# A GNN stack on one core: the first root product in three fp32r passes, and low parts in another order

## The diff under test

- The first root product takes `h1` and the root weight `w0[0]` in high and low parts and makes three fp32r passes per chunk, as the second convolution did (`loop` replaces `loop0` and `loop1`). ScalarE makes two more high halves of w0 and VectorE two more low halves, and VectorE makes the low part of the turned h1.
- The low halves of w0 are made in the order of the list `LOWS`. `low0(0, 0)` stands ahead of x1, `low0(0, 1)` ahead of the low parts of h1, and `low0(1, 1)` behind the low parts of the adjacency.
- `norm_row` (with the reciprocal ahead of it) and the low part of the second bias row move behind the last low half of w0 in VectorE's list.
- The high parts of `bias_hl` and `ev`, and the masking of `ev_hi` (from VectorE to ScalarE), stand ahead of `weighted(4)`, with the two new high halves.
- ScalarE instead of VectorE copies the second half of `t_sb`.
- x2 is made by one operation 512 wide instead of two 256 wide.

```diff
@@ -41,6 +41,9 @@
 ROWS = KEYS + 4128
 ARENA = ROWS + 12288
 
+LOWS = {"w0_lo": [(0, 0), (0, 1), (1, 0), (2, 0), (1, 1), (2, 1), (3, 0), (3, 1), (4, 0), (4, 1)],
+        "w1_lo": [(k, i) for k in range(BASES + 1) for i in range(2)]}
+
 NORM, W1, EK, EQ, IDXB, IDXM, S2, COMP, SMALLS = 0, 16, 32, 36, 40, 41, 42, 43, 51
 
 
@@ -94,8 +97,8 @@
         q_t = at("q_t", [P, 2, P], F32, KEYS + 3104)
 
         w0 = [tile(f"w0_{k}", 2 + k) for k in range(BASES + 1)]
-        w0_lo = [None] + [tile(f"w0_lo{k}", 2 + k, F32R) for k in range(1, BASES + 1)]
-        w0_hi = [None] + [tile(f"w0_hi{k}", 7 + k, F32R) for k in range(1, BASES + 1)]
+        w0_lo = [tile(f"w0_lo{k}", 2 + k, F32R) for k in range(BASES + 1)]
+        w0_hi = [tile(f"w0_hi{k}", 7 + k, F32R) for k in range(BASES + 1)]
         w1 = [tile(f"w1_{k}", k) for k in range(BASES + 1)]
         w1_lo = [tile(f"w1_lo{k}", k, F32R) for k in range(BASES + 1)]
         w1_hi = [tile(f"w1_hi{k}", slot, F32R) for k, slot in enumerate((12, 13, 7, 8, 9))]
@@ -103,7 +106,7 @@
         g_hl = at("g_hl", [P, 2, DC, BASES, P], F32R, PAIRS + 2 * TILE)
         adj_hl = at("adj_hl", [P, 2, 2, BASES, P], F32R, TYPES)
         h2_hl = at("h2_hl", [P, 2, D], F32R, TYPES + 8192)
-        h1_t = at("h1_t", [P, DC, P], F32, GATE_ROWS)
+        h1t_hl = at("h1t_hl", [P, 2, DC, P], F32R, GATE_ROWS)
         h2t_hl = at("h2t_hl", [P, 2, DC, P], F32R, ONES)
         h1_hl = at("h1_hl", [P, 2, D], F32R, KEYS)
         u_w = sb("u_w", [P, DC, RANK])
@@ -191,7 +194,7 @@
             pair_rows type_rows type_n_rows type_n_rows_v t_half t_used t0_taken t1_taken g_done g_taken s_done s_taken
             kq_done kq_taken kq_turned kq_t_ready qk_done v_done v_hi v_lo
             att_max prob_ready mass_ready mass_hi mass_rows p_turned p_t_hi p_t_lo mass_t_ready rows_hi rows_lo ev_hi ev_masked ev_split low_row_ready m_done x1_ready half1 var1 std1 rstd1 nmr_ready
-            h1_ready h1_hi h1_lo h1_turned h1_t_ready mix_done adj_hi adj_lo norm_cols_ready  adj_t_ready
+            h1_ready h1_hi h1_lo h1_turned h1t_hi h1t_lo mix_done adj_hi adj_lo norm_cols_ready  adj_t_ready
             w0_hi w0_lo loop0_used bases0_used agg0_done g0_hi g0_lo conv0_done
             h2_hi h2_lo h2_ready h2_turned h2t_hi h2t_lo w1_hi w1_lo agg1_done g1_hi g1_lo conv1_done
             deg_ready deg_std deg_inv norm_row_ready norm_turned norm_t_ready norm_turned2 norm_adj_ready
@@ -337,11 +340,16 @@
             act.copy(k_te[:, :, 0:P], ps_x[:, 0:2 * P].rearrange("p (c n) -> p c n", c=2)).then_inc(S["kq_t_ready"], 1)
             act.copy(flat(q_t[:]), ps_x[:, 2 * P:D]).then_inc(S["kq_t_ready"], 1)
             weighted(3)
-            weighted(4)
+            act.wait_ge(S["ld_rows"], 16)
+            act.copy(bias_hl[0][:, 0, :], bias_r[:, 0, :]).then_inc(S["rows_hi"], 1)
             act.wait_ge(S["ld_ev"], 16)
             act.copy(ev_hi[:], ev[:]).then_inc(S["ev_hi"], 1)
-            act.wait_ge(S["ld_rows"], 16)
-            act.copy(bias_hl[0][:, 0, :], bias_r[:, 0, :]).then_inc(S["rows_hi"], 1)
+            act.wait_ge(S["low_row_ready"], 1)
+            act.wait_ge(S["ev_hi"], 1)
+            act.activation(ev_hi[:], ev_hi[:].bitcast(F32), ACT.Copy, scale=low_row[:]).then_inc(S["ev_masked"], 1)
+            high0(0, 0)
+            high0(0, 1)
+            weighted(4)
             act.wait_ge(S["g_done"], 1)
             act.copy(gates_sb[0:GATES * DSTM, :], ps_g[0:GATES * DSTM, :]).then_inc(S["g_taken"], 1)
             high0(1, 0)
@@ -380,10 +388,12 @@
             high0(4, 0)
             for i in range(2):
                 act.wait_ge(S["h1_turned"], i + 1)
-                act.copy(flat(h1_t[:, 2 * i:2 * i + 2, :]), turn_banks[0][i][:, 0:HALF]).then_inc(S["h1_t_ready"], 1)
+                act.copy(flat(h1t_hl[:, 0, 2 * i:2 * i + 2, :]), turn_banks[0][i][:, 0:HALF]).then_inc(S["h1t_hi"], 1)
             high0(4, 1)
             act.wait_ge(S["t_half"], 1)
             act.copy(t_sb[:, 0, :], ps_t0[:]).then_inc(S["t0_taken"], 1)
+            act.wait_ge(S["t_used"], EC)
+            act.copy(t_sb[:, 1, :], ps_t1[:]).then_inc(S["t1_taken"], 1)
 
             for layer in range(2):
                 for k in range(3):
@@ -475,7 +485,7 @@
                 dve.tensor_tensor(flat(w_lo[:, c, :]), flat(w[:, c, :]), flat(w_hi[:, c, :]).bitcast(F32), ALU.subtract).then_inc(done, 1)
 
             def low0(k, i):
-                low_half(w0[k], w0_hi[k], w0_lo[k], S["w0_hi"], S["w0_lo"], k - 1, i)
+                low_half(w0[k], w0_hi[k], w0_lo[k], S["w0_hi"], S["w0_lo"], k, i)
 
             def low1(k, i):
                 low_half(w1[k], w1_hi[k], w1_lo[k], S["w1_hi"], S["w1_lo"], k, i)
@@ -542,9 +552,6 @@
                 dve.wait_ge(S["rows_hi"], k + 1)
                 dve.tensor_tensor(bias_hl[k][:, 1, :], bias_r[:, k, :], bias_hl[k][:, 0, :].bitcast(F32), ALU.subtract).then_inc(S["rows_lo"], 1)
 
-            dve.wait_ge(S["ev_hi"], 1)
-            dve.wait_ge(S["low_row_ready"], 1)
-            dve.tensor_scalar(ev_hi[:], ev_hi[:].bitcast(F32), low_row[:], None, ALU.mult).then_inc(S["ev_masked"], 1)
             rows_low(0)
             dve.wait_ge(S["ev_masked"], 1)
             dve.tensor_tensor(ev_hl[:], ev[:], ev_hi[:].bitcast(F32), ALU.subtract).then_inc(S["ev_split"], 1)
@@ -576,6 +583,7 @@
             dve.wait_ge(S["p_t_hi"], 1)
             dve.tensor_tensor(prob_t[:, 1, :], ps_x[:, 0:P], prob_t[:, 0, :].bitcast(F32), ALU.subtract).then_inc(S["p_t_lo"], 1)
             weighted_rows(10)
+            low0(0, 0)
             for i in range(2):
                 h = slice(i * HALF, (i + 1) * HALF)
                 dve.wait_ge(S["m_done"], 1)
@@ -593,24 +601,22 @@
             for c in range(11, EC):
                 weighted_rows(c)
             for i in range(2):
+                dve.wait_ge(S["h1t_hi"], i + 1)
+                dve.tensor_tensor(flat(h1t_hl[:, 1, 2 * i:2 * i + 2, :]), turn_banks[0][i][:, 0:HALF],
+                                  flat(h1t_hl[:, 0, 2 * i:2 * i + 2, :]).bitcast(F32), ALU.subtract).then_inc(S["h1t_lo"], 1)
+            low0(0, 1)
+            for i in range(2):
                 h = slice(i * HALF, (i + 1) * HALF)
                 dve.wait_ge(S["h1_hi"], i + 1)
                 dve.tensor_tensor(h1_hl[:, 1, h], h1[:, h], h1_hl[:, 0, h].bitcast(F32), ALU.subtract).then_inc(S["h1_lo"], 1)
-            dve.wait_ge(S["deg_std"], 1)
-            dve.reciprocal(deg[:, 2:3], deg[:, 1:2]).then_inc(S["deg_inv"], 1)
-            dve.wait_ge(S["deg_inv"], 1)
-            dve.tensor_scalar(norm_row[:], cnt_i[:], deg[:, 2:3], None, ALU.mult).then_inc(S["norm_row_ready"], 1)
-            rows_low(1)
             low0(1, 0)
-            low0(1, 1)
-            dve.wait_ge(S["t_used"], EC)
-            dve.tensor_copy(t_sb[:, 1, :], ps_t1[:]).then_inc(S["t1_taken"], 1)
             low0(2, 0)
             for layer in range(2):
                 for k in range(3):
                     dve.wait_ge(S["adj_hi"], 3 * layer + k + 1)
                     dve.tensor_tensor(adj_of(adj_hl[:, layer, 1, :, :], k), mixed_of(k, BASES * layer, BASES),
                                       adj_of(adj_hl[:, layer, 0, :, :].bitcast(F32), k), ALU.subtract).then_inc(S["adj_lo"], 1)
+            low0(1, 1)
             low0(2, 1)
             for c in range(DC):
                 dve.wait_ge(S["g0_hi"], c + 1)
@@ -620,6 +626,11 @@
             low0(3, 1)
             low0(4, 0)
             low0(4, 1)
+            dve.wait_ge(S["deg_std"], 1)
+            dve.reciprocal(deg[:, 2:3], deg[:, 1:2]).then_inc(S["deg_inv"], 1)
+            dve.wait_ge(S["deg_inv"], 1)
+            dve.tensor_scalar(norm_row[:], cnt_i[:], deg[:, 2:3], None, ALU.mult).then_inc(S["norm_row_ready"], 1)
+            rows_low(1)
             for k in range(2):
                 low1(k, 0)
                 low1(k, 1)
@@ -644,7 +655,10 @@
                 mean, low, x_ready, turned, t_ready = (("mean2", "cen2_low", "x2_ready", "cen2_turned", "cen2_t_ready"),
                                                        ("mean3", "cen3_low", "x3_ready", "cen3_turned", "cen3_t_ready"))[n]
                 dve.wait_ge(S[x_ready], 2)
-                dve.tensor_scalar(neg_mean[:, n:n + 1], tot[:, n, 0:1], tot[:, n, 1:2], -1.0 / D, ALU.add, ALU.mult).then_inc(S[mean], 1)
+                if n == 0:
+                    dve.tensor_scalar(neg_mean[:, 0:1], tot[:, 0, 0:1], -1.0 / D, None, ALU.mult).then_inc(S[mean], 1)
+                else:
+                    dve.tensor_scalar(neg_mean[:, 1:2], tot[:, 1, 0:1], tot[:, 1, 1:2], -1.0 / D, ALU.add, ALU.mult).then_inc(S[mean], 1)
                 dve.wait_ge(S[mean], 1)
                 dve.tensor_scalar(cen[:, 0:HALF], x[:, 0:HALF], neg_mean[:, n:n + 1], 0.0, ALU.add, ALU.max).then_inc(S[low], 1)
                 for i in range(2):
@@ -652,10 +666,8 @@
                     dve.tensor_copy(flat(cen_t[:, 2 * i:2 * i + 2, :]), cen_banks[i][:, 0:HALF]).then_inc(S[t_ready], 1)
 
```

(48 more changed lines are left out.)

## The computation

```python
edge_index = jnp.stack([src, dst])
h = jnp.maximum(_layernorm(x, axis=-1), 0.0)
x = x + attention(h, edge_index, edge_weight1, ...)        # A = softmax(...), A @ v plus edge terms
h = jnp.maximum(_layernorm(x, axis=-1), 0.0)
x = x + relational(h, src, dst, edge_type_8, ...)
...                                                        # low rank layer, then degree-normalised layer

def _rel_graph_conv(h, src, dst, etypes, norm, basis, comp, bias, loop_w, apply_relu):
    hb = jnp.einsum('nd,bdo->bno', h, basis)
    coef = comp[etypes]
    m = coef[:, 0, None] * hb[0][src]
    for b in range(1, basis.shape[0]):
        m = m + coef[:, b, None] * hb[b][src]
    m = m * norm[:, None]
    agg = jax.ops.segment_sum(m, dst, num_segments=n)
    out = agg + bias + h @ loop_w                          # h @ loop_w: the root product
    if apply_relu:
        out = jax.nn.relu(out)
    return out
# called twice: (basis0, loop0, relu), then (basis1, loop1, no relu)
```

## Where the time went without the edit

| | |
|---|---|
| median of 3 runs | 93.2 us (93.09 to 93.36) |
| the profiled execution's own time | 93.34 us |
| its span in the profile | 91.5 us |
| TensorE matmul busy | 87.0 us (95%), 393 instructions |
| VectorE busy | 63.8 us (70%), 155 instructions |
| ScalarE busy | 50.2 us (55%), 101 instructions |
| chain that ended last | PE 73%, DVE 17%, DMA 3%, ACT 3% |
| granted TensorE clock | full (2.4 GHz) in all 40 slices |

### Its profile

One profiled execution on the slowest core, in us unless ns is written; L12 is line 12 of the kernel. 1 busy time (PEld: TensorE's weight loads), 2 busy tenths in 40 slices (PEclk: granted clock), 3 DMA queues, 4 the chain that ended last, 5 costly groups with the idle time before them and its releaser, 6 DMA issues.

```text
span 91.5 us, 1192 instructions
## 1 busy us (share of the span) xinstructions
PE 87.0 (95%) x393; PEld 63.9 (70%) x393; DVE 63.8 (70%) x155; ACT 50.2 (55%) x101; POOL 8.1 (9%) x27
## 2 busy tenths in 40 slices
PE   5999999989999999999999999999999999999970
PEld 3684588755386888766788878588888876667830
DVE  0499999965956899976599999449998007245040
ACT  6049780398979599926399481279900005316200
POOL 6378300000000000000000000140000000000000
PEclk9999999999999999999999999999999999999999
DMA  2898999999999700000291069991000000000003
GB/s 29 242 336 277 404 396 387 387 387 388 272 335 380 267 26 0 0 0 0 43 366 56 0 190 399 377 358 51 0 0 0 7 0 0 0 0 0 0 0 115
DMA packets 8403, 14.82 MB, mean 162 GB/s; under 512 B 1159, under 2 KB 1415, under 8 KB 8398
## 3 DMA queue, kind: packets, MB, share of 16 engines
q1 hardware_dynamic: 8384, 14.73, 47.1%
q10 hardware_dynamic: 14, 0.02, 0.1%
HBM read 14.49 MB, written 0.26 MB: 161 GB/s over the span
## 4 chain that ended last, share of the span: by engine, by line
PE 73%; DVE 17%; DMA 3%; ACT 3%; issue 1%; DVEq 0%
PE ps_t L704 12%; DVE pair_oh L458 7%; PE ps_b L760 4%; PE ps_o L798 4%; DMA r<-in_x 3%; PE ps_s L913 2%; PE ps_o L857 2%; PE ps_s L682 2%; PE ps_o L856 2%; PE ps_a L844 2%; PE ps_o L858 2%; PE ps_a L845 2%; PE ps_a L857 2%; PE ps_a L856 2%; PE ps_o L849 2%; PE ps_o L845 2%
## 5 line engine op out<-in xcount | busy, mean ns | idle before, releaser
L475 DVE TENSOR_TENSOR w_lo<-w,w_hi 128x1024 fp32r<-128x1024 f32 x18 | 20.8, 1214 | 0.0
L309 ACT CAST w_hi<-w 128x1024 fp32r<-128x1024 f32 x18 | 17.9, 1064 | 0.0
L704 PE MATMUL ps_t<-pair_oh,type_n 128*128 128x512 f32 x64 | 16.5, 403 | 0.0
L704 PEld LDWEIGHTS ps_t<-pair_oh,type_n 128*128 128x128 f32 x64 | 11.7, 188 | 3.1 <-issue 0.6
L303 ACT ACTIVATE type_n<-type_oh,norm_hl 128x256 fp32r<-128x256 f32 x16 | 7.1, 499 | 4.2 <-DVE type_oh L463 4.2
L458 DVE TENSOR_SCALAR pair_oh<-iota,keys 128x512 fp32r<-128x512 f32 x16 | 6.8, 487 | 0.0
L682 PE MATMUL ps_o<-zeros 128*128 128x256 bf16 x23 | 5.3, 417 | 1.1 <-DVE zeros L486 1.1
L431 ACT ACTIVATE r<-r,neg_mean 128x256 f32<-128x256 f32 x1 | 0.5, 508 | 10.1 <-DVE neg_mean L647 10.1
L292 POOL TENSOR_TENSOR r<-h_hl 128x256 f32<-128x256 f32 x2 | 1.4, 738 | 49.0 <-DVE h_hl L629 49.0
L469 DVE TENSOR_SCALAR type_n<-iota,keys,norm_hl 128x256 fp32r<-128x256 f32 x16 | 5.5, 409 | 0.0
L682 PEld LDWEIGHTS ps_o<-zeros 128*128 128x128 bf16 x23 | 3.2, 144 | 2.4 <-DVE zeros L486 1.1
(11 more groups left out here) (280 smaller groups left out, 180.7 us busy)
## 6 DMA issues: line engine op xcount, KB each, us to landing
w<-in_conv SPq DMA_DIRECT2D x10, 1024.0 KB, 10.8
wkq<-in_wkq SPq DMA_DIRECT2D x4, 256.0 KB, 3.8
wv<-in_wv SPq DMA_DIRECT2D x1, 1024.0 KB, 7.7
w<-in_w SPq DMA_DIRECT2D x1, 1024.0 KB, 8.4
r<-in_x SPq DMA_DIRECT2D x1, 256.0 KB, 2.7
bias<-in_biases SPq DMA_DIRECT2D x1, 256.0 KB, 9.6
out<-h SPq DMA_DIRECT2D x2, 128.0 KB, 1.7
u_w<-in_u SPq DMA_DIRECT2D x1, 128.0 KB, 14.4
```

The lines of the kernel that those rows point to most:

```text
L309: act.copy(flat(w_hi[:, c, :]), flat(w[:, c, :])).then_inc(done, 1)
L475: dve.tensor_tensor(flat(w_lo[:, c, :]), flat(w[:, c, :]), flat(w_hi[:, c, :]).bitcast(F32), ALU.subtract).then_inc(done, 1)
L704: last = pe.matmul(ps_t[i][:], type_n[:, c % NORM_RING, j, i * P:(i + 1) * P], pair_oh[:, c, :], start=(c == 0 and j == 0), stop=(c == EC ...
```

## Expected

TensorE's matmul order and its waits bound the kernel from 20 us on. Late norm_row shifts the chain by 1.9 us, earlier savings included; less 0.15 for x2: 93.2 + 1.9 - 0.15 = 94.9 us, range 94.0 to 96.3.

## Timing with the edit

The kernel now needs 1.1% more time.

| kernel | executions, us | median |
|---|---|---|
| before | 93.09 to 93.53 | 93.28 |
| with the change | 93.98, 94.50, 95.72, 95.95 | 95.11 |

The changed kernel is slower by 1.8 us in the median. The ratio to the kernel before is 1.0106 (95% interval 1.007 to 1.0141), and it counts only the two executions at the full TensorE clock. The two at 95.7 and above had a mean granted clock of 0.982; they are left out of that ratio, but they turn out to be an effect of the change. The profiled execution is one of them: 95.95 us, span 94.2 us. The median of 95.11 lies between the two groups, where no execution was.

The account below looks back on a forecast made before the run.

Parts of the forecast that it names:

- TensorE's order bounds the kernel there: From 20 us on TensorE works almost without a gap; late norm_row shifts its whole chain to the end by 1.9 us.
- The date of norm_row: VectorE's queue restarts at 38.1 us, 15.9 us of work follow, so norm_row is ready near 54.0.
- The savings: TensorE's chain gets shorter in three places, the root product, the wait before L756 and x2: 1.2 us in all.
- ScalarE's reordering: Moving weighted(4)'s neighbours into ScalarE's idle time takes away TensorE's 0.35 us wait before L756.
- The root product in three passes: First root product: twelve single-pass matmuls at 0.23 us take 2.76 instead of 3.44 us, 0.68 less.
- The x2 made in one operation: The merged x2 near the end saves perhaps 0.15 us.
- The cost of the stand: TensorE reaches the turn of norm_row at 51.1 us and stands some 2.9 us, passing it 1.9 us later than before.
- The clock: After standing 3 us TensorE might return at a lower granted clock and lose another microsecond or more; no separate chance given.

## Looking back

### Why the prediction was right, and where its terms were off

The prediction was 94.9 us, and the median is 95.11. The main cause is the one it named: the changed kernel makes `norm_row` on VectorE behind the last low half of w0, while TensorE's list still asks for it before the third basis. TensorE stands for 2.1 us. With `norm_row` alone made early again, and all else of the change kept, the kernel took 91.88 us; with the late `norm_row` alone put into the kernel before, it took 94.78.

- **That TensorE's order bounds the kernel there, and one late input shifts everything behind it.** Right. `norm_row` was ready at 52.91, the chain ran through VectorE's queue with no gap above 0.03 us from 37.00 on, and making it one low half (1.14 us) earlier took the time at full clock to 93.09 us. The Trainium skill, "TensorE: Matmul & The Clock Gate", section "Architectural detail: the array is 16× 32×32, not 1× 128×128", says that VectorE's queue is strictly first in, first out. The trace agrees: ScalarE had given the square root that `norm_row` needs at 33.87 us, and the vector operation started at 52.62.
- **The date of norm_row, forecast at 54.0.** The amount of work was right: I counted 15.9 us from the second low part of the turned h1 on, and the trace has 37.34 to 52.91, 15.6 us. The start was mis-sized. I had VectorE begin this work at 38.1, later than before, because a low half now stands ahead of x1; it began at 37.34, since the attention part ran earlier by more than that low half costs (x1 began at 28.33 instead of 28.90).
- **The savings, forecast at 1.2 us.** They are 1.34 us, measured on the kernel with `norm_row` early. By the timelines ScalarE's reordering gave at least 0.58 instead of 0.35: the value product started at 20.12 instead of 21.00, and 0.30 of these 0.88 us was there already at the edge chunk ahead (18.32 and 18.62). TensorE lost the wait of 0.35 and also the slow pass behind it (the eight small matmuls took 1.13 us in the chain before and 0.90 after). The 0.30 may count too: with only the late `norm_row` put into the kernel before, TensorE was at that chunk at 18.01 and then waited 1.03 us for ScalarE, so there an earlier arrival gained nothing. The root product in three passes gave 0.55 instead of 0.68: from its start to the first matmul of the aggregate it went from 5.39 to 4.84 us. The x2 made in one operation gave 0.13 against 0.15 (from its start to the start of the centring 1.06 before, 0.93 after).
- **The cost of the stand, forecast at 2.9 us of standing.** TensorE came at 50.8 and went on at 52.96. In the timeline the third basis began 2.49 us behind the start of the transpose of `norm_cols` (53.05 less 50.56), and 0.13 behind it with `norm_row` early, so the stand cost 2.36 us with the slower first transpose in it (0.33 in the chain instead of 0.11). At full clock the change is therefore 2.36 - 1.34 = 1.0 us slower, 94.2 us, and the first run's two executions at full clock measured 93.98 and 94.50.
- **The clock, named as a risk upward and left out of the sum.** It belongs in the sum. In six of eight executions the clock fell to 1.2 GHz for about 3 us behind the stand; the third basis took 4.24 us instead of the 2.75 of the kernel with `norm_row` one low half earlier, and the fourth began 1.6 us later by it. These executions took 95.42 to 95.95 us. With 17 small matmuls in the stand, and `norm_row` just as late, it came in none of ten, and in none of the fourteen executions of the two kernels with a stand of 1.0 or 1.2 us. The Trainium skill, "TensorE: Matmul & The Clock Gate", section "What's actually happening", says that the clock is set by how busy TensorE has been of late, and lists two states, 1.2 and 2.4 GHz. The trace agrees with both: only the kernel whose TensorE stood for 2.1 us lost the clock, and the windows show 1.00 and 0.50, and between them only where a window spans the switch.

The cause and the direction were right, but that the median came within 0.2 us of the forecast is luck. Two errors offset: at full clock the kernel is 0.7 us faster than I forecast (the stand cost 2.36 us instead of 2.9, the savings were 1.34 instead of 1.2), and the clock added 1.6 us in most executions. With two low-clock executions in four, 95.11 is a middle between the groups; the changed kernel run once more had four in four and took 95.78. A forecast of two times, 94.2 and 95.8, would have told more than 94.9.

### What to carry to other kernels

When an operation moves back in one engine's list, look for who asks for it in another engine's list, and add up the queue ahead of it: here a 0.3 us operation behind some 15 us of other work stopped the bounding engine for 2.1 us and turned a saving of 1.34 us into a loss. Put small operations with an early consumer where their engine stands idle anyway (VectorE stood for 2.6 us ahead of the low parts of the turned h1, and with `norm_row` made there TensorE did not wait for it at all). Price a stand of TensorE above its length: with the slow restart, and with what the clock may lose behind it.

### What the runs showed of the hardware

- A stand of 2.1 us brought TensorE's granted clock from 1.00 to 0.50 for about 3 us in six of eight executions, at a cost of 1.6 us; stands of 1.0 and 1.2 us left it at a mean of 0.994 or more in all 14 executions (the kernel before: 0.996 or more). A stand of 2.1 us filled with 2.0 us of small matmuls on zeros left it at 0.996 or more in all ten, although 0.3 us of waiting stayed.
- The drop came about a microsecond after TensorE had started again, not in the stand: at 53.29 to 54.2 us the matmuls still started 0.23 us apart.
- The first transpose behind a stand took 0.33 us in the chain instead of 0.11, in all three kernels with a stand, and also behind the 0.3 us of waiting that stayed in the filled one, so the length of the stand does not matter for it.
